# Four graph layers in one kernel: loads ahead of stores in the DMA queue, and one subtraction moved from VectorE to GpSimd

## What was changed

In each tick SyncE's queue now holds the loads first (dense input two ticks ahead, masks, edge tiles), then the store of the gathered rows in `a0`, the dense store and the edge stores; before, the stores stood first and the dense load last. The difference of input and candidate in the recurrent dense units is computed by GpSimd, ahead of its roots and gathers of the tick; VectorE's next instruction waits for it on the same signal as before. The edge units' own difference (`e2`) stays on VectorE.

```diff
--- before.py
+++ after.py
@@ -543,23 +543,14 @@
                 sp.dma_start(x3[u % 2], edge_rows(tables[3], u, N)).then_inc(x3d_in.of(u), 16)
 
             for t in range(-3, NT):
-                if t >= 0:
-                    if t - 1 in started and started[t - 1] // ND == L31:
-                        dense_x3_load(started[t - 1])
-                    for name, u, k in steps_at(t, (2,)):
-                        if name == "b3.1":
-                            edge_x3_load(u)
-                    if t - 3 in started:
-                        dense_store(started[t - 3])
-                    for name, u in tails_at(t):
-                        if name in INTO:
-                            sp.wait_ge(*s[name]["out"].at(u))
-                            sp.dma_start(edge_rows(tables[INTO[name]], u, N), eo[u % 2]
-                                         ).then_inc(e_stored.of(u), 16)
-                    for name, u, k in steps_at(t, (0,)):
-                        if name == "a0":
-                            sp.wait_ge(*gathered_d.at(u))
-                            sp.dma_start(edge_rows(xd0, u, 0), exd[u % 4]).then_inc(xd0_stored.of(u), 16)
+
+                if t - 1 in started and started[t - 1] // ND == L31:
+                    dense_x3_load(started[t - 1])
+                for name, u, k in steps_at(t, (2,)):
+                    if name == "b3.1":
+                        edge_x3_load(u)
+                if t + 2 in started:
+                    dense_load(started[t + 2])
                 for name, u, k in steps_at(t + 1, (0,)):
                     if name in QUICK:
                         mask_load(name, u)
@@ -570,8 +561,18 @@
                     if name not in QUICK:
                         mask_load(name, u)
                         edge_loads(name, u)
-                if t + 2 in started:
-                    dense_load(started[t + 2])
+                if t >= 0:
+                    for name, u, k in steps_at(t, (0,)):
+                        if name == "a0":
+                            sp.wait_ge(*gathered_d.at(u))
+                            sp.dma_start(edge_rows(xd0, u, 0), exd[u % 4]).then_inc(xd0_stored.of(u), 16)
+                    if t - 3 in started:
+                        dense_store(started[t - 3])
+                    for name, u in tails_at(t):
+                        if name in INTO:
+                            sp.wait_ge(*s[name]["out"].at(u))
+                            sp.dma_start(edge_rows(tables[INTO[name]], u, N), eo[u % 2]
+                                         ).then_inc(e_stored.of(u), 16)
             dense_done(sp, L31)
 
         @block.gpsimd
@@ -662,7 +663,15 @@
                         t = max(starts[0] - 3, starts[u] - 8 + (j // 2 if every == 2 else 0))
                         gather_at.setdefault(t, []).append((name, turn, u, j))
 
+            def mix(gd):
+
+                i = gd - L2 * ND
+                pool.wait_ge(*d2["n"].at(i))
+                gp.tensor_tensor(pT[gd % 2], xT[gd % 3], pT[gd % 2], ALU.subtract).then_inc(d2["diff"].sem, 1)
+
             for t in range(NT):
+                if t - 2 in started and started[t - 2] // ND == L2:
+                    mix(started[t - 2])
                 if tanh_at(t):
                     roots(t)
                 for name, turn, u, j in gather_at.get(t, ()):
@@ -1637,8 +1646,6 @@
                     ve.scalar_tensor_tensor(xT[gd % 3], banks[3], derived[:, ALGAM:ALGAM + 1], xT[gd % 3], ALU.mult, ALU.add
                                             ).then_inc(d0["leak"].sem, 1)
                 elif layer == L2:
-                    dve.wait_ge(*d2["n"].at(i))
-                    ve.tensor_tensor(pT[gd % 2], xT[gd % 3], pT[gd % 2], ALU.subtract).then_inc(d2["diff"].sem, 1)
                     dve.wait_ge(*d2["tz"].at(i))
                     dve.wait_ge(*d2["diff"].at(i))
                     ve.scalar_tensor_tensor(pT[gd % 2], flat(vr[gd % 2]), -1.0, pT[gd % 2], ALU.add, ALU.mult
```

## What the kernel has to compute

```python
def gru_cell(x, h):                  # x: summed messages of the node, h: the node's features
    gi = x @ W_ih.T + b_ih
    gh = h @ W_hh.T + b_hh
    r = sigmoid(i_r + h_r)
    z = sigmoid(i_z + h_z)
    n = tanh(i_n + r * h_n)          # the candidate
    return (1.0 - z) * n + z * h     # = n + z * (h - n): the difference h - n

x = layernorm(x + L0(x))             # attention with gate
x = layernorm(x + L1(x))             # max-pooled messages
x = layernorm(x + L2(x))             # recurrent: messages = segment_sum(h[src] @ W_msg.T + b_msg + emb[type])
x = layernorm(x + L3(x))             # two attention layers with layernorm (called L30 and L31 below)
```

## Where the time went without the edit

| what | value |
|---|---|
| median of 3 runs | 4212.15 us (4211.98 to 4218.58) |
| the profiled execution's own time | 4218.03 us, its span 4216.2 us |
| TensorE matmul (PE) busy | 3512.9 us, 83% of the span |
| VectorE (DVE) busy | 2880.7 us, 68% |
| ScalarE (ACT) busy | 2125.2 us, 50% |
| GpSimd (POOL) busy | 2099.1 us, 50% |
| mean granted TensorE clock | 0.947 of full |
| DMA | 139 GB/s on average |
| chain that ended last | PE 50%, DVE 19%, ACT 8%, issue 7%, POOL 7%, DMA 6%, SyncE's queue 2% |

### One profiled run, no edit

How to read it: one execution, slowest core, us unless ns; L and a number is a source line. 1 busy time by engine, 2 the same in 40 slices (tenths; PEclk the granted TensorE clock), 3 DMA queues, 4 the chain that set the end, 5 groups by cost and what they waited for, 6 DMA issues and landing times.

```text
span 4216.2 us, 65317 instructions
## 1 busy us (share of the span) xinstructions
PE 3512.9 (83%) x21452; PEld 2712.6 (64%) x21452; DVE 2880.7 (68%) x5211; ACT 2125.2 (50%) x4915; POOL 2099.1 (50%) x2218
## 2 busy tenths in 40 slices
PE   4999995778888798888799987777777888998997
PEld 4888885766666665555455554446766666886776
DVE  5666656666766677777677774455557887777897
ACT  2555553455555576655455543334434444664454
POOL 5666667777300164666445554445760000772566
PEclk8999997899999999999999998898778999998999
DMA  3444453333333465444344444345764565885453
GB/s 100 138 142 138 138 122 57 73 105 112 114 111 110 134 195 150 129 136 137 113 113 128 131 121 123 113 117 175 210 186 146 170 175 159 256 254 163 119 147 111
DMA packets 598038, 587.50 MB, mean 139 GB/s; under 512 B 70851, under 2 KB 431955, under 8 KB 597668
## 3 DMA queue, kind: packets, MB, share of 16 engines
q1 hardware_dynamic: 541260, 496.96, 39.2%
q0 software_dynamic: 56448, 86.36, 8.6%
HBM read 381.07 MB, written 206.27 MB: 139 GB/s over the span
## 4 chain that ended last, share of the span: by engine, by line
PE 50%; DVE 19%; ACT 8%; issue 7%; POOL 7%; DMA 6%; SPq 2%; DVEq 0%; ACTq 0%; POOLq 0%
PE psum L714 25%; PE psum L698 6%; DMA xr<-table 5%; POOL kept L601 5%; PE psum L702 3%; DVE agg L1678 3%; DVE xo L1602 2%; DVE dsm L1582 2%; PE psum L767 2%; PE psum L811 2%; DVE mid L1722 1%; PE psum L769 1%; PE psum L770 1%; POOL dsm L618 1%; DVE esm L1582 1%
## 5 line engine op out<-in xcount | busy, mean ns | idle before, releaser
L601 POOL DMA_INDIRECT kept<-table,row_at x784 | 799.4, 1020 | 1001.5 <-DMA table<-eo 779.8
L1582 DVE TENSOR_REDUCE dsm<-xo 128x4 f32<-128x512 f32 x490 | 333.6, 681 | 393.7 <-ACT xo L1252 393.5
L1252 ACT ACTIVATE xo<-psum 128x512 f32<-128x512 f32 x490 | 291.7, 595 | 468.0 <-PE psum L714 388.3
L698 PE MATMUL psum<-ident,xr 128*128 128x128 f32 x1960 | 322.1, 290 | 158.0 <-DMA xr<-table 128.5
L1602 DVE TENSOR_TENSOR xo<-psum,dsm 128x512 f32<-128x512 f32 x490 | 336.9, 688 | 135.9 <-ACT dsm L1197 78.1
L702 PE MATMUL psum<-split,ones_bf 128*128 128x512 bf16 x637 | 257.0, 403 | 203.5 <-DVE xT L1637 74.2
L698 PEld LDWEIGHTS psum<-ident,xr 128*128 128x128 f32 x1960 | 245.3, 150 | 238.0 <-DMA xr<-table 156.5
L714 PE MATMUL psum<-wt,xT 128*128 128x128 f32 x2352 | 396.9, 297 | 0.0
L714 PEld LDWEIGHTS psum<-wt,xT 128*128 128x128 f32 x2352 | 372.7, 213 | 18.6 <-issue 3.6
L1205 ACT COPY xT<-psum 128x512 f32<-128x512 f32 x490 | 281.0, 573 | 55.7 <-PE psum L698 55.6
L678 POOL DMA_INDIRECT out_x<-kept,end_at x196 | 197.6, 1008 | 181.2 <-DVE kept L1609 121.2
(11 more groups left out here) (334 smaller groups left out, 9271.0 us busy)
## 6 DMA issues: line engine op xcount, KB each, us to landing
table<-xo SPq DMA_DIRECT2D x392, 256.0 KB, 2.1
xr<-table SPq DMA_DIRECT2D x392, 256.0 KB
exd<-table SPq DMA_DIRECT2D x294, 256.0 KB, 4.6
table<-eo SPq DMA_DIRECT2D x196, 256.0 KB
x<-table SPq DMA_DIRECT2D x147, 256.0 KB
mask<-same_row SPq DMA_DIRECT2D x245, 128.0 KB
xr<-in_x SPq DMA_DIRECT2D x98, 256.0 KB
out_x<-xo SPq DMA_DIRECT2D x98, 256.0 KB, 2.3
```

Of the source, the lines that this page charges most:

```text
L601: gp.indirect_dma_start(out=kept[:, G * u + j, :], out_offset=None, in_=table, in_offset=bass.IndirectOffsetOnAxis(ap=rows_at[:, G * u + j ...
L698: last = te.transpose(bank[:, j * P:(j + 1) * P], rows_in[:, j, :], ident[:, :])
L1252: sc.activation(flat(xo[gd % 3]), banks[sum_bank(gd)], ACT.Square, scale=INV_ROOT).then_inc(d["sq"].sem, 1)
L1582: ve.tensor_reduce(to, squares, AX, ALU.add).then_inc(signal.sem, 1)
```

## On the chip

Faster: a run takes 1.0% less time than it did.

The changed kernel takes 4174.34 us (median of 6 runs, 4167.46 to 4179.37) against 4215.36 us for the kernel before beside it (6 runs, 4209.53 to 4226.25): ratio 0.9898, 95% interval 0.9879 to 0.9916, 41 us saved. The profiled execution took 4179.05 us, its span is 4177.3 us.

The account below looks back on a forecast made before the run. The prediction saw the change acting through SyncE's queue, where loads wait behind stores, and the recurrent dense units, with TensorE's idle time capping the largest gain. 65 + 20 + 5 - 30 = 60 us saved: 4152 us, between 4080 and 4212.

Parts of the forecast that it names:

- The gain from the loads: SyncE's loads issued ahead of stores: 65 us in light dense units, 20 in the recurrent layer, 5 elsewhere; 90 gained.
- Its largest term: Light dense units, 2500 to 2850 us: dense-input loads leave the wait behind stores; 65 us saved.
- The bound: Light dense units: the gain can't exceed TensorE's idle time, about 83 us of the 350.
- The recurrent units' own loads: Recurrent layer: loads have 55 us of the 760 us chain, other waits close behind; 20 us saved.
- The 5 us counted for the rest of the kernel: Elsewhere in the kernel a few loads come earlier; 5 us saved.
- The stage paced by GpSimd's gathers: Behind the light dense units, 49 units of four gathers take 249 us whatever the loads do; nothing counted.
- The cost of the move: Recurrent dense units: GpSimd's difference adds 0.65 us in 49 of 98 units, 32 us; 30 us counted lost.
- half of the units come out even: Recurrent dense units outside the 49 of 98 where VectorE waited for the candidate: no loss from the moved difference.
- The way to a slower kernel that was named: GpSimd's difference over 2.2 us or queued: 157 us lost against 90 gained, 4280 us; slower given 0.11.

## Review

### Why the prediction was right, and where its two sizes were off

**The direction and the range held.** 4152 us were forecast, 4080 to 4212 as the range, and 4174 us were measured: 41 us saved against 60. The main cause of the outcome is the reorder of SyncE's queue: with it alone, the difference left on VectorE, the kernel took 4107.7 us against 4217.0, 109 us less. The move of the difference alone made it 69 us slower (4285.7 us). The changed kernel is the sum of the two. That the total came this near is in part luck: the gain was counted 19 us too small and the loss 37 us too small, and the two errors partly cancel.

**The gain from the loads: 90 us forecast, 109 measured.** Its largest term, 65 us, stood for the light dense units (those of the next layer, beside the second half of the recurrent edge pass). The step said that their loads stand behind stores in SyncE's queue and have 37.6% of the chain there, and that TensorE's idle time, 83 us of 350, is the most that can come back. With the loads first they had no share in that chain that the profile lists, and the stretch shrank by 84 us (352 to 268) with that change alone, more than the bound. The bound counted TensorE's busy time as fixed. It was not fixed: idle time fell by 53 us, from 85 to 32, less than the 65 counted, and busy time by 31 us, from 267 to 236, for the same matmuls at a granted clock of 1.00 instead of 0.91. Behind one wait of 3.55 us, at a clock of 0.59, eight matmuls took 1.92 us where eight of the same form took 1.05 us soon after. A wait that comes with a lowered clock costs twice, once as idle time and once as slower work behind it. The reorder moved several loads and stores at once; that it was the dense loads rests on the chain, and they were not moved alone.

**The recurrent units' own loads: 20 us forecast, 7 measured.** That step took a share of a chain for a gain. Loads had 55 us of 760 there, but when they came early the stretch went only from 886 to 879 us, with TensorE's wait for an earlier unit's output at 71.9 us where it had been 65.9 (1610 to 2460 us). That the next wait ended at nearly the same time is a reading of these two numbers and was not tested further. The 5 us counted for the rest of the kernel were 12 us in the profiled executions.

**The stage paced by GpSimd's gathers: nothing forecast, 2 to 5 us measured.** 196 gathers of 0.96 us before and 0.95 after, with 0.3 us of issue each, have with all issue time 71 and 73% of that stretch's chain; it is 345, 340 and 343 us long in the kernel before, with the reorder alone and with both parts. Early loads bought next to nothing there, as said.

**The cost of the move: 30 us forecast, 67 measured.** This is the term that was most mis-sized, and the step that failed is that half of the units come out even. The moved difference needs the candidate, the tanh output that ScalarE writes; VectorE's next operation, the gate, multiplies the difference. The prediction took 0.65 us more per unit (1.17 us on GpSimd by an estimate, 0.69 on VectorE, 0.15 of handover, for which no row was given). That is close: GpSimd's difference took 1.272 us, started 0.09 us behind the candidate where GpSimd was free, and VectorE's gate followed 0.10 us later. The 1.17 us had been scaled from another kind of operation, so that they fit is luck. But the prediction charged this only in the 49 units in which VectorE had stood waiting for the candidate. In the changed kernel VectorE stood for GpSimd in 94 of 98 units, 199.1 us in all, where it had stood 41.3 us for the candidate. In 47 of the units GpSimd was still issuing gathers when the candidate was ready and started 0.5 to 2.7 us late, once 12.6 us: 85 us in all, twice the 42 us by which VectorE came late where it subtracts itself. From the candidate's end to the gate's start a unit took 2.34 us on average, 1.23 us with the reorder alone: 109 us over 98 units, of which 67 us became time.

**How the wait became time.** VectorE works through its stages in order. The row sum of an earlier unit stood right behind the gate that waits for GpSimd. Behind the row sum stand the inverse root, the normed output and TensorE's next use of the PSUM bank that this output is read from, for which TensorE waited 93.2 us instead of 71.9 with the reorder alone (1610 to 2460 us). Over the recurrent stretch the move added 42 us of TensorE's idle time and 24 us of its busy time (785 to 809 us for the same matmuls, the granted clock 0.96 instead of 0.99): again a wait paid twice. With the row sum put ahead of the gate in the changed kernel, the time fell by 76 us to 4098.6 us and the stretch to 875 us, the wait for the bank to 56.7 us, although GpSimd's difference stayed as long. The same swap with the difference on VectorE gave 4109.9 us, 2 us from the 4107.7 us without the swap, so it is no gain of its own. That settles that the cost lay in what stood behind the wait.

**Why "VectorE does something else meanwhile" is only half a way out.** An idle subtraction of the same size on GpSimd, with VectorE's own difference in place and nobody waiting for GpSimd's, cost 101 us (4208.9 us), more than the moved one: VectorE's difference, its gate and the addition behind it took 1147, 1037 and 762 ns beside it instead of 687, 692 and 685. Two idle fills of 637 ns each at the same place, which read nothing, cost 4 us (4111.9 us) and left these three operations alone. So a GpSimd operation on two SBUF tiles and a VectorE operation on two SBUF tiles take turns, and the row sum, which reads one tile, is the right thing to put beside it: 0.69 us beside GpSimd's difference, 0.68 elsewhere. The Trainium skill, "SBUF — State Buffer", section "SBUF: two separate sides", states it as an exclusive hold by whichever starts first, for VectorE operations with two SBUF inputs against a GpSimd operation that reads SBUF; the traces agree, with 1.57 us for an operation of 0.69 us that ended 0.55 us behind GpSimd's.

**The way to a slower kernel that was named** had two halves: the difference takes over 2.2 us, or it queues behind gathers and roots, and each of 98 units loses 1.6 us. The first did not come: the median is 1.272 us and the longest 2.171. The second came in half of the units: behind gathers GpSimd started 1.6 us late on average in 46 units and 12.6 us in one. It did not make the kernel slower because it was not every unit, not all of the delay became time, and the reorder gave 109 us.

### What to carry to other kernels

Read a change of two parts as two changes: here 109 us won and 67 lost look like a modest gain of 41 us, and leaving the second part out, or moving one stage of VectorE, gives the whole. In a queue that works in order, put what others will need soon (loads) ahead of what waits for a late result (stores), and on a compute engine put independent work, with one SBUF input, between a hand-off and the operation that needs it back. Here the operation that was moved and waited for at once cost 67 us, 0.68 us in each of 98 units. A busy share does not say whether an engine is free at the moment an operation is due: GpSimd, busy for half of the span, was behind its gathers in 47 of the 98 units.

### What was not expected of the hardware

- GpSimd's and VectorE's operations with two float32 tiles in SBUF do not run side by side: VectorE's 0.69 us became 1.57 us and up to 2.37 us in collisions, GpSimd's 1.27 us became 1.77 us, and 98 such operations that nobody needed cost 101 us. Fills of 1.27 us per unit cost 4 us.
- The fills were not without effect: VectorE's bfloat16 operation on one tile took 1.05 us where it met one, at most 0.54 us elsewhere.
- The Trainium skill, "GPSIMD Engine Reference", section "4.1 Engine selection", states about twice VectorE's time for elementwise work with two inputs. Here it is 1272 against 691 ns, 1.84 times.
- With the waits for loads gone, the granted TensorE clock of a stretch was 1.00 instead of 0.91, and TensorE's busy time for the same work fell by 31 us. The wait for GpSimd did the reverse: 0.96 instead of 0.99, and 24 us more.
